# Two gated layers with a mixture of experts on eight cores: the prologue's order, late small rows and the order of weight fetches

### What is the reference?

```python
x = x + tanh(g_xattn[0]) * L0_xattn(layernorm(x), ctx, lens, W_in, b_in, g_res, g_init)
x = x + tanh(g_ffn[0])   * L0_ffn(layernorm(x), Wg, bg, W0, b0, W1, b1, W2, b2)
x = x + tanh(g_xattn[1]) * L1_xattn(layernorm(x), ctx, Wq, Wkv, null_kv, Wout, ...)
x = x + tanh(g_ffn[1])   * L1_ffn(layernorm(x), ...)

# L0_xattn: h = rmsnorm(x, g_res) @ W_in.T + b_in
#           depooled = decaying scan over rmsnorm(ctx, g_init)[:, :256], gathered by
#                      cumsum(boundaries(cumsum(lens)))
#           return depooled + h
# L0_ffn:   logits = x @ Wg + bg; top 2 of 8 experts, softmax over the two
#           per expert: ((x @ W0 + b0) * silu(x @ W1 + b1)) @ W2 + b2, weighted sum
```

### Which lines change?

The rows g_init and g_res are loaded from SyncE's queue, behind x and ahead of ctx. "fan" is split: g_init is spread behind the count of hits, and the other rows (with the router's bias) behind the transposes. The statistics of x stand ahead of "steps". The bias b_in is no longer part of the products' accumulation: VectorE adds it to x, scaled by the gate, and the router's bias is added by VectorE as well. Keys, values, dispatch and slot weights change places on TensorE, weight splits on VectorE, and GpSimd's fetches stand ahead of low parts and split pieces. Two comparisons and multiplications of the router's choice become one operation per batch entry.

```diff
-    FANB, WINB, IDXB, ZB, OUTB = 2, 4, 5, 6, 7
+    FANB, WINB, IDXB, ZB, OUTB, PRODB = 2, 4, 5, 6, 3, 7
     CONSTS = 11
     GINIT, BIN, GRES, LENS = (i * D for i in range(4))
-    FGATES, FGRES = 0, 4
+    FGRES, FBG, FGATES = 0, KD, KD + E
...
-        self.by_dve = Steps(c, "by_dve", "row lensf hot step var z0 z1 decay cg wTs pick")
-        self.by_act = Steps(c, "by_act", "root0 ssq0 ssq1 root1 gres decay ztc")
-        self.by_pe = Steps(c, "by_pe", "spread lengths fan hits steps zt wT out")
+        self.s_len, self.s_win, self.s_ctx, self.s_scales, self.s_rows = (c.sem(n) for n in ("len", "win", "ctx", "scales", "rows"))
+        self.by_dve = Steps(c, "by_dve", "row lensf hot var step z0 z1 decay cg wTs pick")
+        self.by_act = Steps(c, "by_act", "root0 ssq0 ssq1 root1 decay ztc gres")
+        self.by_pe = Steps(c, "by_pe", "spread lengths hits scales steps zt wT fan out")
...
     def load(self, sp):
         A, S = self.A, self.S
         sp.dma_start(S.x[:, :, :], A["x"].rearrange("b p d -> p b d")).then_inc(S.s_x, 16)
+        for at, name in ((self.GINIT, "L0_xattn_g_init"), (self.GRES, "L0_xattn_g_res")):
+            sp.dma_start(self.rows[0:1, at:at + D], A[name][0:D].rearrange("(a n) -> a n", a=1)).then_inc(self.s_scales, 16)
         sp.dma_start(self.ctx[:, :, :], A["ctx_2048"].rearrange("b p d -> p b d")).then_inc(self.s_ctx, 16)
...
         act.dma_start(self.counts[0:1, 0:T], A["mask_BxS2_if0"].rearrange("(a b) s -> a (b s)", a=1)).then_inc(self.s_len, 16)
         act.dma_start(self.graw[0:1, 0:2], row(A["g_xattn"])).then_inc(self.s_rows, 16)
         act.dma_start(self.graw[0:1, 2:4], row(A["g_ffn"])).then_inc(self.s_rows, 16)
-        for at, name in ((self.GINIT, "L0_xattn_g_init"), (self.BIN, "L0_xattn_b_in"), (self.GRES, "L0_xattn_g_res")):
-            act.dma_start(self.rows[0:1, at:at + D], row(A[name][0:D])).then_inc(self.s_rows, 16)
+        act.dma_start(self.rows[0:1, self.BIN:self.BIN + D], row(A["L0_xattn_b_in"])).then_inc(self.s_rows, 16)
...
         self.by_pe.wait(act, "fan")
+        act.activation(self.gres[:, :], S.ps[:, self.OUTB, self.FGRES:self.FGRES + KD + E], ACT.Copy).then_inc(self.by_act.sem, 1)
         act.activation(S.gates[:, :], S.ps[:, self.OUTB, self.FGATES:self.FGATES + 4], ACT.Tanh).then_inc(S.s_gates, 1)
-        act.activation(self.gres[:, :], S.ps[:, self.OUTB, self.FGRES:self.FGRES + KD], ACT.Copy).then_inc(self.by_act.sem, 1)
...
-    def fan(self, pe):
+    def fan_scales(self, pe):
+
+        pe.wait_ge(self.s_scales, 32)
+        pe.matmul(self.S.ps[:, self.FANB, 0:D], self.ones_row(), self.rows[0:1, self.GINIT:self.GINIT + D], start=True, stop=True
+                  ).then_inc(self.by_pe.sem, 1)
+
+    def fan(self, pe, router):
 
         bank = self.S.ps[:, self.OUTB, :]
-        pe.wait_ge(self.s_rows, 80)
-        pe.matmul(self.S.ps[:, self.FANB, 0:D], self.ones_row(), self.rows[0:1, self.GINIT:self.GINIT + D], start=True, stop=True)
+        for k in range(KD):
+            pe.matmul(bank[:, self.FGRES + k:self.FGRES + k + 1], self.rows[0:1, self.GRES + k * P:self.GRES + (k + 1) * P],
+                      self.tri[0:1, 0:1], start=True, stop=True)
+        pe.wait_ge(self.s_rows, 48)
+        pe.wait_ge(router.s_w, 32)
+        pe.matmul(bank[:, self.FBG:self.FBG + E], self.ones_row(), router.brow[0:1, :], start=True, stop=True)
         pe.matmul(bank[:, self.FGATES:self.FGATES + 4], self.ones_row(), self.graw[0:1, :], start=True, stop=True)
-        for k in range(KD):
-            mm = pe.matmul(bank[:, self.FGRES + k:self.FGRES + k + 1], self.rows[0:1, self.GRES + k * P:self.GRES + (k + 1) * P],
-                           self.tri[0:1, 0:1], start=True, stop=True)
-        mm.then_inc(self.by_pe.sem, 1)
+        pe.matmul(bank[:, D:2 * D], self.ones_row(), self.rows[0:1, self.BIN:self.BIN + D], start=True, stop=True
+                  ).then_inc(self.by_pe.sem, 1)
 
...
-            out = self.S.ps[:, self.OUTB, b * D:(b + 1) * D]
-            pe.matmul(out, self.ones_row(), self.rows[0:1, self.BIN:self.BIN + D], start=True, stop=False)
-            pe.matmul(out, self.pick[:, b, :], self.cg[:, b, :], start=False, stop=False)
+            out = self.S.ps[:, self.PRODB, b * D:(b + 1) * D]
+            pe.matmul(out, self.pick[:, b, :], self.cg[:, b, :], start=True, stop=False)
...
-    def normalise(self, dve):
+    def statistics(self, dve):
 
         S, link = self.S, self.S.link
         dve.wait_ge(S.s_x, 16)
         link([dve.bn_stats(self.raw[:, b, :], S.x[:, b, :]) for b in range(NT)][-1])
         link([dve.bn_aggr(self.mv[:, b, :], self.raw[:, b, :]) for b in range(NT)][-1])
         dve.tensor_scalar(self.rstd[:, :], self.mv[:, :, 1], 1.0 + RMS_EPS, RMS_EPS * LN_EPS, ALU.mult, ALU.add).then_inc(self.by_dve.sem, 1)
+
+    def normalise(self, dve):
+        S, link = self.S, self.S.link
...
+    def bias(self, dve):
+
+        S = self.S
+        dve.wait_ge(S.s_gates, 1)
+        self.by_dve.wait(dve, "z1")
+        S.link([dve.scalar_tensor_tensor(out=S.x[:, b, :], in0=S.ps[:, self.OUTB, D:2 * D], scalar=S.gates[:, 0:1], in1=S.x[:, b, :],
+                                         op0=ALU.mult, op1=ALU.add) for b in range(NT)][-1])
+
     def residual(self, dve):
         S = self.S
         x = S.x[:, :, :].rearrange("p t d -> p (t d)")
         self.by_pe.wait(dve, "out")
-        dve.wait_ge(S.s_gates, 1)
-        S.link(dve.scalar_tensor_tensor(out=x, in0=S.ps[:, self.OUTB, :], scalar=S.gates[:, 0:1], in1=x,
+        S.link(dve.scalar_tensor_tensor(out=x, in0=S.ps[:, self.PRODB, :], scalar=S.gates[:, 0:1], in1=x,
...
-        link(dve.tensor_tensor(kept[:, :, :], left[:, :, :], row(top), ALU.is_equal))
-        link(dve.tensor_tensor(kept[:, :, :], kept[:, :, :], self.desc[:, :].unsqueeze(1).broadcast_to([P, NT, E]), ALU.mult))
+        link([dve.scalar_tensor_tensor(out=kept[:, b, :], in0=left[:, b, :], scalar=top[:, b:b + 1], in1=self.desc[:, :],
+                                       op0=ALU.is_equal, op1=ALU.mult) for b in range(NT)][-1])
...
-    def logits(self, pe, whole, s_copied, ones_row):
+    def logits(self, pe, whole, s_copied):
 
         pe.wait_ge(self.s_w, 32)
         pe.wait_ge(s_copied, 1)
         for b in range(NT):
             out = self.S.ps[:, self.LOGITB, b * E:b * E + E]
-            pe.matmul(out, ones_row, self.brow[0:1, :], start=True, stop=False)
             for k in range(KD):
-                mm = pe.matmul(out, whole[:, k, b * P:b * P + P], self.wraw[:, k, :], start=False, stop=(k == KD - 1))
+                mm = pe.matmul(out, whole[:, k, b * P:b * P + P], self.wraw[:, k, :], start=(k == 0), stop=(k == KD - 1))
         mm.then_inc(self.s_lg, 1)
 
-    def shifted(self, dve):
+    def shifted(self, dve, bias):
 
         dve.wait_ge(self.s_lg, 1)
+        self.S.link(dve.tensor_tensor(self.lg[:, :, :], self.S.ps[:, self.LOGITB, 0:NT * E].rearrange("p (t e) -> p t e", e=E),
...
-                    if (r, st, b) == (0, 0, 0):
-                        mm.then_inc(self.stream.s_used, KC)
...
+                        if (n, which, j, i, k) == (0, 0, 0, 0, 0):
+                            mm.then_inc(self.stream.s_used, KC)
...
-            for n in range(3):
+            for n in range(5):
                 la.split_piece(pool, n)
             for n in range(4, 8):
                 ffn0.fetch(pool, n)
             low(2)
+            low(5)
+            la.split_piece(pool, 5)
             ffn0.fetch(pool, 8)
             ffn0.fetch(pool, 9)
-            low(5)
-            la.split_piece(pool, 3)
+            la.split_piece(pool, 6)
+            la.split_piece(pool, 7)
             ffn0.fetch(pool, 10)
             low(8)
-            la.split_piece(pool, 4)
+            la.split_piece(pool, 8)
             cross.consts(pool)
             la.consts(pool)
-            for n in range(11, 3 * E, 3):
-                for i in range(n, n + 3):
-                    if i < 3 * E:
-                        ffn0.fetch(pool, i)
-                low(n)
-                if n < 17:
-                    for i in range(2):
-                        la.split_piece(pool, 5 + 2 * (n - 11) // 3 + i)
+            for n in range(11, 14):
+                ffn0.fetch(pool, n)
+            low(11)
+            for n in range(14, 19):
+                ffn0.fetch(pool, n)
+            low(14)
+            for n in range(19, 22):
+                ffn0.fetch(pool, n)
+            low(17)
+            ffn0.fetch(pool, 22)
+            ffn0.fetch(pool, 23)
+            low(20)
+            low(23)
             W.low(pool, Stream.Q)
             W.low(pool, Stream.OUT)
             for b in range(NT):
...
             S.want_table(act, ACT.Sqrt)
             dp.roots(act)
             S.want_table(act, ACT.Exp)
-            dp.gates(act)
             dp.decays(act)
             dp.copy_turned(act)
+            dp.gates(act)
             for b in range(NT):
                 kv.context_high(act, b)
```

(68 more changed lines are left out.)

### What does the profiler show before the change?

The page is one execution under the profiler, slowest core; times in us unless marked ns, Lnnn a source line. Parts: engine busy times, 40 slices in busy tenths (PEclk is TensorE's granted clock), DMA queues, the critical chain, the costliest instruction groups (busy, mean ns, idle before and its releaser), DMA issues. The chain is left out here.

```text
span 314.9 us, 6517 instructions; the slowest of 8 cores (307.0 to 314.9 us)
## 1 busy us (share of the span) xinstructions
PE 264.4 (84%) x2723; PEld 211.6 (67%) x2723; DVE 199.6 (63%) x381; ACT 116.8 (37%) x268; POOL 156.1 (50%) x171
## 2 busy tenths in 40 slices
PE   2678969979989968989987757989969489999994
PEld 1546834759979746879986734866737266888883
DVE  2598698786799392585837305686785872653442
ACT  1172332233443411344332305366123292754550
POOL 3562183560999586494963193042799960000000
PEclk9999989989999996999997959999998855999999
DMA  7992088394621382538399977810030000000000
GB/s 193 304 254 52 3 279 258 102 300 133 252 96 56 109 290 62 217 125 276 143 341 287 290 271 199 289 52 2 3 133 2 0 2 2 0 2 0 2 0 33
DMA packets 15121, 42.63 MB, mean 135 GB/s; under 512 B 1838, under 2 KB 8934, under 8 KB 11510
## 3 DMA queue, kind: packets, MB, share of 16 engines
q0 software_dynamic: 3456, 25.17, 23.7%
q1 hardware_dynamic: 11336, 16.93, 17.9%
q10 hardware_dynamic: 302, 0.14, 0.2%
HBM read 41.97 MB, written 0.26 MB: 134 GB/s over the span
## 5 line engine op out<-in xcount | busy, mean ns | idle before, releaser
L217 POOL TENSOR_TENSOR g_ws_lows<-g_ws_raw 128x512 bf16<-128x512 f32 x80 | 83.3, 1076 | 29.8 <-DMA g_ws_raw<-in_L_ffn_W,g_ws_idx 21.9
L195 POOL DMA_INDIRECT g_ws_raw<-in_L_ffn_W,g_ws_idx x24 | 33.0, 1377 | 42.2 <-DVE g_ws_idx L864 12.9
L217 DVE TENSOR_TENSOR g_ws_lows<-g_ws_raw 128x2048 bf16<-128x2048 f32 x18 | 48.9, 2717 | 6.4 <-DMA g_ws_raw<-in_L_ffn_W,g_ws_idx 6.4
L1078 PE MATMUL banks<-e_ztr,g_ws_raw 128*128 128x256 bf16 (+6 forms) x512 | 48.4, 249 | 0.0
L1078 PEld LDWEIGHTS banks<-e_ztr,g_ws_raw 128*128 128x128 bf16 x512 | 43.9, 157 | 1.2 <-issue 0.2
L1098 PE MATMUL banks<-g_ws_raw,g_e_hg 128*128 128x256 bf16 (+5 forms) x176 | 28.7, 292 | 10.0 <-DVE g_e_hg L1173 4.3
L1142 ACT ACTIVATE g_e_acted<-banks,g_eb_col 128x256 f32<-128x256 f32 (+6 forms) x64 | 19.7, 379 | 46.8 <-PE banks L1078 46.8
L1167 DVE SCALAR_TENSOR_TENSOR banks<-banks,g_eb_col,g_e_acted 128x256 f32<-128x256 f32 (+6 forms) x64 | 19.6, 365 | 27.1 <-PE banks L1078 21.5
L1098 PEld LDWEIGHTS banks<-g_ws_raw,g_e_hg 128*128 128x128 bf16 (+5 forms) x176 | 18.1, 108 | 17.2 <-issue 7.6
L1078 PE MATMUL banks<-e_ztr,g_ws_lows 128*128 128x256 bf16 (+6 forms) x256 | 27.2, 245 | 0.4 <-DVE g_ws_lows L217 0.4
L1266 DVE TENSOR_TENSOR g_e_hg<-banks,g_e_hg 128x512 bf16<-128x512 f32 x16 | 11.1, 692 | 21.5 <-ACT g_e_hg L1261 21.5
(11 more groups left out here) (334 smaller groups left out, 490.4 us busy)
## 6 DMA issues: line engine op xcount, KB each, us to landing
g_ws_raw<-in_L_ffn_w SPq DMA_DIRECT2D x16, 512.0 KB, 8.0
g_ws_raw<-in_L_xattn_Wkv SPq DMA_DIRECT2D x4, 1024.0 KB, 13.2
g_ws_raw<-in_L_xattn_Wq SPq DMA_DIRECT2D x1, 1024.0 KB, 10.2
g_ws_raw<-in_L_xattn_Wout SPq DMA_DIRECT2D x1, 1024.0 KB, 18.8
dp_ctx<-in_ctx SPq DMA_DIRECT2D x1, 512.0 KB, 5.6
g_ws_raw<-in_L_ffn_W,g_ws_idx POOLq DMA_INDIRECT x24, 9.4
g_sh_x<-in_x SPq DMA_DIRECT2D x1, 256.0 KB, 2.9
dp_win<-in_L_xattn_W_in SPq DMA_DIRECT2D x1, 256.0 KB, 5.9
```

The lines of the kernel that those rows point to most:

```text
L195: pool.indirect_dma_start(out=self.raw[:, i % self.SLOTS, :], out_offset=None, in_=self.tables[which], in_offset=bass.IndirectOffsetOnAxis ...
L217: eng.tensor_tensor(self.lows[:, i % self.SLOTS, cols], self.raw[:, i % self.SLOTS, cols], self.tops(i)[:, cols], ALU.subtract).then_inc(s ...
L1078: mm = pe.matmul(self.S.ps[:, bank, i * cap:(i + 1) * cap], self.stream.part(chunk, wp, KD)[:, k, m:HID0:self.TILES], self.ztr[:, r % 2, a ...
```

### What were the times without the change?

| | before |
| --- | --- |
| median of 3 runs | 318.55 us (318.33 to 319.5) |
| profiled execution, its own time | 317.25 us |
| span of its slowest core | 314.9 us (cores 307.0 to 314.9) |
| mean granted TensorE clock, by core | 0.922 to 0.932 |
| TensorE busy in the span | 264.4 us (84%) |
| VectorE / ScalarE / GpSimd busy | 63% / 37% / 50% |

### Faster or slower?

The kernel now needs 3.6% less time.

| | before | after |
| --- | --- | --- |
| median, 4 runs each | 318.44 us (316.05 to 319.5) | 307.78 us (304.58 to 309.42) |
| ratio, with its 95% interval | | 0.9642 (0.9543 to 0.9741) |
| span of the slowest core | 314.9 us | 306.0 us |
| spans of the eight cores | 307.0 to 314.9 us | 298.2 to 306.0 us |

A forecast was written before the change was run, and what follows sets the result against it. The prediction took a chain through VectorE and TensorE to set the time where the change acts. From 318.55 us it took 5 us for the prologue and 4 us for the experts: 309.5 us, range 304.5 to 314.

The forecast's parts named there:

- The time and the direction: Whole kernel: 309.5 us, range 304.5 to 314; chance of faster by over 0.5% 0.93, within 0.5% 0.04, slower 0.03.
- The addition to x comes 5 us earlier: Prologue: late rows moved away, statistics put into VectorE's idle time; 5.4 + 0.7 - 0.8 - 0.3, about 5 us.
- I expect the 5 us to arrive at the experts: Stage behind the prologue: filled by TensorE, but its inputs move with it, so the 5 us reach the experts.
- I count 4 us: Experts: 4 us from TensorE's waits of 4.3 us for "g_e_hg", 2.2 us for GpSimd's low parts, and the lowered clock.
- The price put on a slower time: Experts: GpSimd's fetches wait for buffers before low parts, TensorE idles 4 us in each of three experts; about 322 us.

### Why was the prediction right in its time and wrong in its sum?

**The main cause.** The kernel went from 318.44 to 307.78 us because of the order of fetches, low parts and splits in the experts. With GpSimd's new list and VectorE's two later splits alone, on the old prologue, the kernel took 306.79 us against 315.97 us for the kernel before beside it (ratio 0.9736, 0.9694 to 0.9778). With everything but that order it was no faster than before: 317.86 us against 318.47 us, ratio 1.007 (1.0003 to 1.0138).

Before, every core had two waits of TensorE that the order took away. The wait of 3.5 to 5.1 us near 119 us came from VectorE, which in the slowest core was busy without a pause from 110.57 us with the constants of the next layers and then a split of 2.28 us, both in one group. The constants up to "g_la_low_rows" took 4.2 us there, beside a low part of GpSimd, and 2.1 us after the change, with none beside them. The wait of 1.8 to 4.5 us near 165 us came from a chunk that was fetched late: GpSimd waited 3.70 us for the chunk of its own low part and worked 5.19 us on it, and only then sent off the next fetches, which had nothing left to wait for; VectorE idled up to 4.5 us for a chunk. Timelines of the slowest core before, VectorE first, then GpSimd:

```profile
116.20 2.28 DVE L217 TENSOR_TENSOR g_ws_lows<-g_ws_raw 128x2048 bf16<-128x2048 f32 x1
...
164.58 2.55 DVE L217 TENSOR_TENSOR g_ws_lows<-g_ws_raw 128x2048 bf16<-128x2048 f32 x1 [4.51 <-DMA g_ws_raw<-in_L_ffn_W,g_ws_idx]
```

```profile
146.80 5.19 POOL L217 TENSOR_TENSOR g_ws_lows<-g_ws_raw 128x512 bf16<-128x512 f32 x4 [3.70 <-DMA g_ws_raw<-in_L_ffn_W,g_ws_idx]
152.15 2.83 POOL L195 DMA_INDIRECT g_ws_raw<-in_L_ffn_W,g_ws_idx  x1 [0.15 <-issue]
```

After, at most 1.2 us is left of the first wait and nothing of the second (waits of 1.3 us near 155 us are new), and the clock, 0.78 from 120 to 135 us and 0.89 from 160 to 175 us in the slowest core before, is 1.00 in both. With the two later splits alone the ratio was 0.9929 (0.9885 to 0.9973), and the first wait at most 2.2 us; what the new list is worth without them was not timed.

**The time and the direction** were forecast at 309.5 us, 304.5 to 314, and came at 307.78 us. That the time came so close is luck: the forecast added 5 us for the prologue, which was worth nothing, and 4 us for the experts, which were worth about twice that.

**The addition to x comes 5 us earlier: right in the slowest cores, but not by its terms.** It starts at 21.21 us and not at 26.22 us there, and ends 3.5 us earlier in the median of the eight. The sum was 5.4 us of idle time and 0.7 us of statistics, less 0.8 us for the bias and 0.3 us for the context. In the slowest cores the normalised tokens are ready 8.3 us earlier (8.40 us and not 16.72): the hits come 4.30 us earlier, the statistics that left the path took 2.0 us there and not 0.7, and the operation on the tokens itself 0.74 us and not 1.70. The bias runs beside the products and cost nothing. But 3.3 us are lost again: the other rows are spread only behind the transposes now, VectorE idles 3.20 us for their copy, and the products take 5.6 us at a granted clock of 0.50, where they took 4.4 us at 1.00 before. The slowest core after (timeline, then window):

```profile
13.83 0.88 DVE L471 TENSOR_SCALAR dp_winT<-banks,dp_gres 128x256 f32<-128x256 f32 x2 [3.20 <-ACT dp_gres L314]
```

```profile
15.60:21.20 5.60, 5.58 (x14) 4.26 (x15) 5.17 (x9) 0.67 (x2) 4.90 (x5) 0.50 1.00 298
```

and before:

```profile
21.80:26.20 4.40, 4.39 (x19) 3.02 (x20) 3.88 (x7) 0.42 (x2) 3.21 (x2) 1.00 0.75 165
```

**"I expect the 5 us to arrive at the experts": wrong, and the step that failed.** The first expert starts at 59.0 us, before at 58.6 (medians of the cores). The prediction called the stretch between x and the experts filled by TensorE, with inputs that move along. But the same change reordered that stretch: TensorE makes three banks of values ahead of the dispatch, ScalarE's list still has the copy of the dispatch first, and it idles 10.1 us, for the last 6 of them with finished values waiting; VectorE idles 8.8 us behind it, and TensorE 3.3 us behind that. With ScalarE's copies put in TensorE's order that wait is gone, but the first expert started at 58.2 us and the time was 307.13 us against 307.78 us: other waits stand right behind (2.3 us for "e_place"). The router's share shrank on its way too: its indices came 3.1 us earlier, not 5. So that the 5 us didn't arrive is shown; the order of the copies is shown as one reason, and how much of the gain could be had with all these lists in order was not measured.

**"I count 4 us" for the experts: too small by half, and with the cause of one wait given to another.** From the first expert to the end of the last it is 127.7 us before and 120.6 us after, 7.1 us less in the median core, and 9.2 us in the time of the kernel with that order alone (8.3 us by the ratio). The prediction took the wait of 3.8 us near 119 us and its low clock, and thought that a split stood there in front of a chunk not landed yet. VectorE didn't wait for a chunk there; with nothing but the two splits moved one step later it shrank to at most 2.2 us. The cause that the prediction named is that of the second wait, near 165 us, and this one, with the clock behind it (0.89 for 15 us), it did not price; nor the low parts from 177 to 184 us that TensorE waited 2.1 to 3.0 us for in five cores before, and in none after. Nor did it see the loss in between: the first two experts take 46.8 us in place of 39.4.

**That loss.** Timelines of the slowest core after: VectorE, GpSimd, TensorE.

```profile
90.45 5.21 DVE L217 TENSOR_TENSOR g_ws_lows<-g_ws_raw 128x2048 bf16<-128x2048 f32 x1
95.58 0.68 DVE L1191 TENSOR_TENSOR g_e_hg<-banks,g_e_hg 128x512 bf16<-128x512 f32 x1
96.19 0.86 DVE L1198 SCALAR_TENSOR_TENSOR e_y<-banks,e_wslot,e_y 128x256 bf16<-128x256 f32 x2
```

```profile
89.45 4.05 POOL L217 TENSOR_TENSOR g_ws_lows<-g_ws_raw 128x512 bf16<-128x512 f32 x4
93.43 2.48 POOL L1766 CAST g_la_brow<-lw_braw 1x256 bf16<-1x256 f32 x1
```

```profile
97.14 2.04 PE L1144 MATMUL banks<-g_g_b2row,g_g_cwT 8*128 8x256 f32 x4 [3.34 <-issue]
```

A split takes 2.28 us when nothing is in its way, and 5.21 us here, where it ends 2.2 us behind GpSimd's four low parts. In front of "e_y" that is time on TensorE's path: the profile names no releaser for TensorE's wait of 3.34 us, but in the code it waits for "e_y" here, which is done at 97.05 us. Before, a split of 4.96 us began at 92.39 us, behind "e_y", and cost nothing there. The eight cores after show it too. In two of them GpSimd's low parts began only when the split had ended: it took 2.28 us, there was no wait near 97 us, and the first two experts took 38.9 us; in the other six they took 45.6 to 48.6 us. With GpSimd's list of before kept up to chunk 8, the third expert started at 98.5 us and not at 105.6, so it is the early part of the new list that costs. The time was the same (306.33 against 306.79 us), as the slowest core then waited elsewhere (2.8 us near 127 us).

The Trainium skill, SBUF — State Buffer, section "Who interferes with whom", has a VectorE instruction with two SBUF inputs contend with a GpSimd instruction that reads SBUF, and calls the port pair that they share "an exclusive lock". The split has both its inputs in SBUF, and the trace agrees: 5.21 us in place of 2.28, ending one split's length behind the last of GpSimd's four.

**The price put on a slower time**, GpSimd standing in fetches while low parts are due, 4 us in each of three experts, was not met: TensorE's waits for GpSimd's low parts in the experts went from 5.2 us to none in the slowest cores.

### What carries over to other kernels?

When one engine's list is reordered, walk through the lists of the engines that consume its products: a list left in the old order holds finished work back (here until TensorE waited 3.3 us). Put the issue of a gather ahead of arithmetic in the same list as soon as its buffer is free, and don't put two long jobs of VectorE in one group in front of TensorE. A forecast that adds the gains of two stages needs a reason why the first gain gets through to the second. Compare points of the timeline over all cores, since the time is that of the slowest core, and a change that helps the typical core by 3.5 us can leave it where it was.

### What was not expected of the hardware?

A VectorE split seems to have been held up not for one GpSimd instruction but for a run of them: it took 5.21 us in place of 2.28, and ended 2.2 us after four GpSimd instructions of about 1.0 us each, one right after the other, had ended. The next instruction in GpSimd's list, a cast of one partition's row, then took 2.48 us, as long as the split ran behind it.

A wait's price can be larger than its length. Behind the 3.3 us wait that ended at 97.14 us in the slowest core after, the granted clock from 97 to 104 us was 0.52, so it was nearly all at the lower level of 1.2 GHz:

```profile
97.00:104.00 7.00, 6.86 (x29) 4.70 (x30) 3.91 (x5) 0.60 (x1) 4.31 (x11) 0.52 0.00 0
```

TensorE's group of eight output matmuls took 1.92 us there and 1.07 us at full clock. The Trainium skill, TensorE: Matmul & The Clock Gate, section "HAM oscillation — how this bites in real kernels", describes waits between bursts of matmuls after which the engine starts at the lower clock, and the trace agrees with this row.

The small rows came late when they were issued late: g_res, issued at 2.79 us behind five other loads of its queue and with the 1 MB weight loads on their way, was waited for until 8.77 us. With g_init and g_res issued at 1.29 and 1.79 us, ahead of ctx and the weights, TensorE used g_init at 6.08 us without a wait. Whether the queue or the large loads held g_res up, no run tells apart.
